# A vision block on one core: another order of the work on all five engines, and turn 3's sums on GpSimd

### What does this kernel compute?

```python
def reference(x, cls_tok, ...):                 # x: 4 x 64 x 64 x 64, f32
    h = _L0_tok_ref(x, ...)                     # weights per pixel (1x1, bn, relu, 1x1), then 9 taps of 3x3 summed
    h = concatenate([cls_tok, h], axis=1)       # 4 x 4097 x 64
    h = h + _L0_attn_ref(_layernorm(h), W_Q, W_K, W_V)
    h = h + _L0_ffn_ref(_layernorm(h), Wg, bg, W1, b1, W2, b2)
    return h
# tok:  out = einsum('bckhw,bkhw->bchw', patches, wdyn)          (9 products, summed)
# attn: Q, K = xpos_rope(x @ W_Q), xpos_rope(x @ W_K); ret = (Q K^T) * gamma**(n-m), n >= m; out = ret @ (x @ W_V)
# ffn:  mask = the 2 best of 8 gates; h = gelu(x @ W1 + b1); y = h @ W2 + b2; out = sum over experts of y * mask
```

### What does the change do?

Turn 3's tap products are summed by GpSimd instead of TensorE. GpSimd's sums of a turn are issued as one, four and three (a body before: two of the last turn, three, three), with the norms' powers between. VectorE's gates are cut into `logits` (the two operations that read PSUM) and the rest; rotation, folds, products, `finish`, `f1_low`, `probs`, `states` and the gates follow in another order, and `carried` and `attended` close the body in place of opening the next one. ScalarE's copies and TensorE's transposes, scores, state and attention matmuls are moved to match, q's transpose ahead of k's. In the head the scores, the state and the attention of turn 2 are done before the main loop begins.

```diff
--- before.py
+++ after.py
@@ -185,7 +185,7 @@
         FIRST_PE = 5
 
         def pool_adds(q):
-            return (TAPS - 1) * max(q - 3, 0)
+            return (TAPS - 1) * max(q - 2, 0)
 
         BODIES = range(-2, LAST + 2)
         block = ctx.enter_context(nc.Block())
@@ -284,7 +284,7 @@
             rsqrt(0, 0)
 
             def adds(q, lo, hi):
-                if is_turn(q, 4):
+                if is_turn(q, 3):
                     for a in range(lo, hi):
                         add(q, a)
 
@@ -292,16 +292,19 @@
             rsqrt(1, 0)
             rsqrt(1, 1)
             rsqrt(0, 2)
+            adds(3, 1, 9)
             rsqrt(0, 3)
-            adds(4, 1, 7)
+            adds(4, 1, 3)
+            rsqrt(1, 2)
+            adds(4, 3, 9)
             for f in range(1, LAST + 2):
-                if is_turn(f + 1):
+                adds(f + 4, 1, 2)
+                if is_turn(f + 1, 3):
                     rsqrt(1, f + 1)
-                adds(f + 3, 7, 9)
-                adds(f + 4, 1, 4)
+                adds(f + 4, 2, 6)
                 if is_turn(f + 3):
                     rsqrt(0, f + 3)
-                adds(f + 4, 4, 7)
+                adds(f + 4, 6, 9)
 
 
         @block.scalar
...
@@ -421,24 +422,27 @@
             kt_out(1)
             qt_out(1)
             pz_out(1)
-            tap_out(2)
+            tap_out()
             square(1, 1)
             square(0, 2)
             f1_high(1)
             z_out(2)
             f2_high(1)
             f2_out(0)
-            for s in range(8):
+            for s in range(6):
                 gelu(0, s)
-            y_out(0)
             f2_out(1)
-            for s in range(4):
-                gelu(1, s)
-            tap_out(3)
+            gelu(0, 6)
             kt_out(2)
             qt_out(2)
-            for s in range(4, 8):
+            gelu(0, 7)
+            y_out(0)
+            for s in range(6):
                 gelu(1, s)
+            pz_out(2)
+            gelu(1, 6)
+            gelu(1, 7)
+            square(1, 2)
             square(0, 3)
 
             for f in range(1, LAST + 2):
@@ -450,34 +454,32 @@
                             if f > 1 or s > 7:
                                 gelu(f, s)
 
-                if is_turn(n):
-                    pz_out(n)
-                if is_turn(f - 1, 1):
-                    gelu(f - 1, 15)
-                gelus(0, 2)
                 if is_turn(t):
                     z_out(t)
-                gelus(2, 4)
-                if is_turn(n):
+                gelus(0, 1)
+                if is_turn(n, 3):
                     square(1, n)
-                gelus(4, 5)
+                gelus(1, 3)
                 if is_turn(f - 1, 1):
                     y_out(f - 1)
-                gelus(5, 8)
+                gelus(3, 7)
+                if is_turn(t):
+                    qt_out(t)
                 if is_turn(n):
                     f1_high(n)
-                gelus(8, 11)
                 if is_turn(t):
                     kt_out(t)
-                    qt_out(t)
+                gelus(7, 8)
                 if is_turn(m):
                     square(0, m)
                 if is_turn(n):
                     f2_high(n)
-                gelus(11, 14)
+                gelus(8, 14)
+                if is_turn(t):
+                    pz_out(t)
                 if is_turn(n):
                     f2_out(n)
-                gelus(14, 15)
+                gelus(14, 16)
 
 
         @block.tensor
@@ -539,8 +541,11 @@
                 rot_t(1, kr, t).then_inc(kt_ps, 1)
 
             def qt_mm(t):
-
                 pe.wait_ge(q_rot, t + 1)
+                if t > 0:
+                    pe.wait_ge(sin_mul, t)
+                else:
+                    pe.wait_ge(k_rot, 1)
                 rot_t(0, qr, t).then_inc(qt_ps, 1)
 
             def score_mm(t):
...
@@ -730,33 +734,37 @@
             gate_mm(1)
             f2_mm(0)
             qk_mm(2)
-            pe.wait_ge(gate_read, 2)
-            tap_mm(3, 0, 3)
             pe.wait_ge(tap_sb, 1)
-            for s in range(8):
+            for s in range(6):
                 w1_mm(0, s)
                 if s > 1:
                     w2_mm(0, s - 2)
-            w2_mm(0, 6)
-            w2_mm(0, 7)
             pe.wait_ge(f2_sb, 1)
             f2_mm(1)
-            for s in range(4):
-                w1_mm(1, s)
-            tap_mm(3, 3, 9)
+            w1_mm(0, 6)
+            w2_mm(0, 4)
             kt_mm(2)
             qt_mm(2)
-            for s in range(4, 8):
+            w1_mm(0, 7)
+            for e in range(5, 8):
+                w2_mm(0, e)
+            for s in range(3):
                 w1_mm(1, s)
             score_mm(2)
+            for s in range(3, 6):
+                w1_mm(1, s)
+            pe.wait_ge(gate_read, 2)
+            du_mm(2)
             w2_mm(1, 0)
+            pz_mm(2)
+            for s in range(6, 8):
+                w1_mm(1, s)
+            at_mm(2)
             w2_mm(1, 1)
-            pe.wait_ge(tap_sb, 2)
-            du_mm(2)
-            pz_mm(2)
+            z_mm(3)
 
             for f in range(1, LAST + 2):
-                n, t = f + 1, f + 2
+                n, t, m = f + 1, f + 2, f + 3
 
                 def w1(lo, hi):
                     if is_turn(f):
@@ -770,40 +778,39 @@
                             if f > 1 or e > 1:
                                 w2_mm(f, e)
 
-                w1(0, 2)
-                if is_turn(n):
-                    at_mm(n)
-                if is_turn(t):
-                    z_mm(t)
-                w1(2, 5)
+                w1(0, 3)
                 if is_turn(t):
                     qk_mm(t)
                 w2(f - 1, 6, 8)
-                w1(5, 8)
+                w1(3, 6)
                 if is_turn(f - 1):
                     yt_mm(f - 1)
-                w1(8, 11)
+                w1(6, 8)
                 if is_turn(n):
                     gt_mm(n)
+                if is_turn(t):
+                    qt_mm(t)
+                    kt_mm(t)
                 w2(f, 0, 3)
                 if is_turn(t):
-                    kt_mm(t)
-                    qt_mm(t)
+                    score_mm(t)
                 if is_turn(n):
                     gate_mm(n)
-                w1(11, 14)
-                if is_turn(t):
-                    score_mm(t)
-                w2(f, 3, 6)
+                w1(8, 11)
                 if is_turn(t):
                     pe.wait_ge(gate_read, n + 1)
                     du_mm(t)
+                w1(11, 14)
+                if is_turn(t):
+                    pz_mm(t)
+                w2(f, 3, 6)
                 if is_turn(n):
                     f2_mm(n)
-                w1(14, 15)
-                if is_turn(t):
-                    pz_mm(t)
-                w1(15, 16)
+                if is_turn(t):
+                    at_mm(t)
+                w1(14, 16)
+                if is_turn(m):
+                    z_mm(m)
 
 
         @block.vector
@@ -855,8 +862,8 @@
                 if q > 1 and b == 0:
                     if q == 2:
                         dve.wait_ge(first_ps, 1)
-                    elif q < 5:
-                        dve.wait_ge(tap_ps, TAPS * (q - 3) + 3 * di + 3)
+                    elif q == 3:
+                        dve.wait_ge(tap_ps, 3 * di + 3)
                     else:
                         dve.wait_ge(pool_sum, pool_adds(q - 2) + 3 * di + 2)
                 at = xt[q % 2][:, :, b, di, :]
@@ -957,22 +964,26 @@
 
             def carried(t):
                 dve.wait_ge(u_done, t)
+                dve.wait_ge(pz_ps, t + 1)
                 dve.scalar_tensor_tensor(u_car[:, :], u_in[:, CPT - 1, :], DECAY, du[:, CPT - 1],
                                          ALU.mult, ALU.add).then_inc(du_used, 1)
 
-            def gates(t):
+            def logits(t):
                 n = width(t)
                 dve.wait_ge(gate_ps, t + 1)
-                ps = mb[:, 2, 0:n * 16].rearrange("p (c e) -> p c e", e=16)
-                g, ge, left, one1, one2 = (gs[:, i, 0:n, :] for i in range(5))
-                best, pick = gm[:, 0, 0:n], gm[:, 1, 0:n]
-
-                def wide(a):
-                    return a.unsqueeze(2).broadcast_to([P, n, E])
-
+                ps, g = mb[:, 2, 0:n * 16].rearrange("p (c e) -> p c e", e=16), gs[:, 0, 0:n, :]
                 step(dve.tensor_tensor(g, ps[:, :, 0:E], bg_t.unsqueeze(1).broadcast_to([P, n, E]), ALU.add))
                 settled()
                 dve.tensor_tensor(g, g, ps[:, :, E:2 * E], ALU.add).then_inc(gate_read, 1)
+
+            def gates(t):
+                n = width(t)
+                g, ge, left, one1, one2 = (gs[:, i, 0:n, :] for i in range(5))
+                best, pick = gm[:, 0, 0:n], gm[:, 1, 0:n]
+
+                def wide(a):
+                    return a.unsqueeze(2).broadcast_to([P, n, E])
+
                 dve.wait_ge(gate_read, t + 1)
                 for one in (one1, one2):
```

(101 more changed lines are left out.)

### Where does the old version spend its time?

One profiled execution on the slowest core, in us unless ns is written; L12 is line 12 of the kernel. 1 busy time (PEld: TensorE's weight loads), 2 busy tenths in 40 slices (PEclk: granted clock), 3 DMA queues, 4 the chain that ended last, 5 costly groups with the idle time before them and its releaser, 6 DMA issues.

```text
span 528.6 us, 8622 instructions
## 1 busy us (share of the span) xinstructions
PE 458.6 (87%) x3224; PEld 282.9 (54%) x3224; DVE 417.3 (79%) x748; ACT 270.8 (51%) x498; POOL 208.2 (39%) x151
## 2 busy tenths in 40 slices
PE   4589479647998989898989898989898989999996
PEld 0225255434665656565656565656565556666552
DVE  0378593699899999999999999999999998564510
ACT  2331224205565647474646464656565646665653
POOL 2010200376373737374645555556464744110100
PEclk9678769858899999999999999999999999999999
DMA  8796001010101110211111110202020001010101
GB/s 298 255 416 174 0 1 62 1 61 1 63 20 63 21 63 20 63 21 63 20 62 23 31 52 18 67 9 74 1 83 1 20 1 21 1 20 1 22 20 21
DMA packets 26325, 29.55 MB, mean 56 GB/s; under 512 B 22284, under 2 KB 22668, under 8 KB 25644
## 3 DMA queue, kind: packets, MB, share of 16 engines
q1 hardware_dynamic: 25852, 28.71, 17.5%
q10 hardware_dynamic: 432, 0.30, 0.2%
HBM read 24.22 MB, written 4.79 MB: 55 GB/s over the span
## 4 chain that ended last, share of the span: by engine, by line
DVE 46%; PE 29%; issue 13%; POOL 8%; DMA 2%; ACT 1%; DVEq 0%; SPq 0%; POOLq 0%; ACTq 0%
PE yb L644 7%; DVE prod L866 7%; POOL h L278 5%; PE zb L628 4%; DVE qr L911 4%; DVE gs L980 4%; DVE f_t L885 3%; PE zb L629 3%; POOL st L270 3%; DVE gs L986 3%; DVE kr L911 3%; DVE sinm L899 3%; DVE prob L923 2%; DVE z2tok L846 2%; DVE xm L834 2%
## 5 line engine op out<-in xcount | busy, mean ns | idle before, releaser
L278 POOL TENSOR_TENSOR h<-h,prod 128x512 f32<-128x512 f32 x91 | 132.5, 1456 | 109.5 <-DVE prod L866 103.2
L368 ACT ACTIVATE hid<-zb 128x512 f32<-128x512 f32 (+1 forms) x264 | 138.5, 586 | 36.8 <-PE yb L644 20.9
L644 PE MATMUL yb<-hid,w_t 128*64 128x512 f32 (+1 forms) x528 | 124.6, 596 | 0.0
L270 POOL TENSOR_TENSOR st<-st,neghalf 128x8 f32<-128x8 f32 (+1 forms) x34 | 53.6, 1577 | 170.0 <-DVE st L840 170.0
L628 PE MATMUL zb<-f_t,w_hi 128*128 128x512 f32 (+1 forms) x264 | 113.8, 431 | 1.3 <-issue 0.7
L629 PE MATMUL zb<-f_t,w_lo 128*128 128x512 f32 (+1 forms) x264 | 104.1, 395 | 0.0
L866 DVE TENSOR_TENSOR prod<-xt,wd 128x768 f32<-128x768 f32 x96 | 91.1, 985 | 0.8 <-DMA wd<-wdd 0.8
L628 PEld LDWEIGHTS zb<-f_t,w_hi 128*128 128x128 f32 x264 | 50.3, 190 | 27.8 <-ACT hid L368 16.1
L644 PEld LDWEIGHTS yb<-hid,w_t 128*64 128x64 f32 x528 | 34.0, 136 | 55.1 <-issue 44.4
L359 ACT ACTIVATE f_t<-mb 64x512 fp32r<-64x512 f32 (+1 forms) x33 | 19.2, 581 | 82.9 <-PE mb L489 78.8
L629 PEld LDWEIGHTS zb<-f_t,w_lo 128*128 128x128 f32 x264 | 50.5, 191 | 7.3 <-issue 0.2
(11 more groups left out here) (121 smaller groups left out, 693.3 us busy)
## 6 DMA issues: line engine op xcount, KB each, us to landing
xt<-xs SPq DMA_DIRECT2D x16, 792.0 KB, 4.3
out<-o_t SPq DMA_DIRECT2D x32, 128.0 KB
ximg<-x SPq DMA_DIRECT2D x2, 1024.0 KB, 7.0
ximg<-x SPq DMA_DIRECT2D x1, 2048.0 KB, 8.7
cos_t<-tabcos SPq DMA_DIRECT2D x1, 1792.0 KB, 13.9
sin_t<-tabsin SPq DMA_DIRECT2D x1, 1792.0 KB, 17.5
wd<-wdd SPq DMA_DIRECT2D x8, 144.0 KB, 3.2
wdd<-wsb SPq DMA_DIRECT2D x4, 144.0 KB
```

The source lines that it names most:

```text
L270: pool.tensor_tensor(st[i][:, 2, 0:w], st[i][:, 1, 0:w], neghalf[:, 0:w], ALU.pow).then_inc(rstd[i], 1)
L278: pool.tensor_tensor(acc, prod[:, 0] if a == 1 else acc, prod[:, a], ALU.add).then_inc(pool_sum, 1)
L368: act.activation(hid[:, s % 8, 0:w], zb[h % 3][:, 0:w], ACT.Gelu).then_inc(hid_sb, 1)
L644: last = pe.matmul(y[D * b:D * b + D, 0:w], w2_t[:, e * D:e * D + D], hid[:, (nb * e + b) % 8, 0:w], start=False, stop=e == E - 1)
```

### How long did it take before?

| | |
|---|---|
| median of 3 runs | 532.93 us (532.16 to 534.01) |
| profiled execution: time, span | 530.38 us, 528.6 us |
| busy: TensorE, VectorE, ScalarE, GpSimd | 458.6 (87%), 417.3 (79%), 270.8 (51%), 208.2 (39%) us |
| in 265 to 317 us (52 us): TensorE, VectorE, ScalarE, GpSimd | 47.85, 49.71, 29.82, 28.49 us |
| in 450 to 475 us (25 us): TensorE, VectorE, ScalarE, GpSimd | 25.00, 16.05, 15.90, 3.27 us |
| mean of one, 160 to 450 us: product L866 | 952 ns |
| the same: z2tok and ztok, both L846 | 1354 and 684 ns |
| the same: folds qr and kr, both L911 | 1660 and 1178 ns |
| mean of a GpSimd sum L278, whole kernel | 1456 ns |
| VectorE's wait for attention (PE L609), 160 to 450 us | 7.0 us in 11 times |

### Did it help?

Change in run time: -4.2%.

The kernel after takes 510.58 us (median of 4 runs, 509.96 to 510.88) against 532.62 us before; the ratio is 0.958, 95% interval 0.956 to 0.9601. The profiled execution has a span of 509.0 us against 528.6.

What follows compares the result with a forecast made beforehand. The prediction took VectorE, held by GpSimd's sums, to set the turn above TensorE's 24.7 us. Its sum: 532.9 us less 20 for eleven turns and 4 for the head, tail unchanged, gives 509 us, range 501 to 524.

Steps and rivals of the forecast that it cites:

- TensorE's own work: Main loop: TensorE alone needs 24.7 us of the 27.16 us turn; VectorE with GpSimd adds the other 2.5.
- About 4 us of holding: Old turn: VectorE operations waiting on GpSimd sums lose about 4 of 26.6 us; 1.5 to 2 us remains after.
- VectorE's 24.5 us: New turn in the main loop: VectorE needs about 24.5 us once five sums stand beside reads of PSUM.
- 0.6 us of new waiting for du: New turn, before states: VectorE perhaps waits 0.6 us more, for du.
- a turn of 25.3 us: Main loop: the turn becomes 25.3 us, 1.85 us less, eleven times, for 20 us.
- 26.6 us of work: Old turn: the 26.6 us of which about 4 us are lost to holding.
- The head: Before the steady turns: TensorE gives up turn 3's nine tap sums, turn 2's scores and attention come earlier; 4 us gained.
- the count against it: Head: turn 3's norm waits for eight GpSimd sums, set against TensorE's relief; no separate size, 4 us gained in all.
- The tail: End of the kernel: it is TensorE's alone and stays as it was, no gain or loss.
- The way to a slower kernel: Main loop: late sums hold three operations a full microsecond each, du and gates add 2; turn 28, kernel 542 us; slower 0.09.
- the three late sums: New turn: GpSimd's three sums behind the last product, said to meet the next product, ztok and the centring.

### Why was the prediction right, and where its terms were off?

The kernel was forecast to fall from 532.9 to 509 us (range 501 to 524), because VectorE set the turn and lost time to GpSimd's sums; it came to 510.58 us.

**The main cause.** In the old order GpSimd's sums of the tap products held five VectorE operations with two SBUF inputs in each turn: the two folds (the last step of the rotation of q and k), z2tok (the scaling of the second norm) and two steps of the gates. That was 4.05 us in a turn of 27.16 us, in which TensorE alone needs 24.7. In the new order three of the sums run beside operations that read PSUM, three operations are held, for 2.7 us, and the turn is 25.47 us. This was shown from both sides. With three sums put back beside the gates, and nothing else changed, the new kernel took 531.1 us, 20.5 us of the 22 gone. With seven of eight sums cut to an eighth of their width the old order took 494.5 us and the new one 498.7: with the collisions nearly gone the new order has no gain. The granted clock has no part in the turn; it is 1.00 in the steady turns of both kernels.

**TensorE's own work, put at 24.7 us a turn.** Right for the old order: with short sums it measured 24.69 us. The new order of TensorE costs 0.23 us more, 24.92, with short sums as well as in the turn after the last products; the forecast took the same floor for both.

**About 4 us of holding, of which 1.5 to 2 were to stay.** The first is right; the second was mis-sized. Ztok (the scaling of the first norm) is held for 0.95 us, one centring for 1.0, z2tok for 0.70: 2.7 us. The places were named rightly, but for the product, which was not held: a sum waited for it instead.

**VectorE's 24.5 us, 0.6 us of new waiting for du (the change of the attention state) before the states, and a turn of 25.3 us.** The two terms add up to 25.1 and not to 25.3. Measured are 25.2 us of VectorE's work, as more holding stayed, and 0.28 us of waiting for du. The one term was 0.7 us too low and the other 0.3 too high, so what adds up to 25.1 came to 25.47, near the 25.3 that was written. The old turn's 0.6 us of waiting for the attention is gone, as the forecast, which starts from 26.6 us of work, had taken it.

**The head, put at 4 us.** Mis-sized: 2.4 us by the second body of the main loop. The step that failed is the count against it, which named the wait of turn 3's norm for its eight sums; VectorE did not wait for those. It waited 6.76 us for turn 4's sums instead, six of which took 8.94 us in a row, and behind it TensorE stood 11.95 us for z2tok. So of 5.2 us gained at the first body 2.8 were lost again. The clock took part in this, by how much is open: from 66 to 132 us its mean is 0.69 of full speed, where the kernel before had 0.78. Turn 3 on GpSimd is worth its place: with its sums on TensorE again the kernel took 515.4 us, as they delay turn 2's scores by 4.0 us, and the second body then comes 2.1 us later than in the kernel before. So the moved scores and attention of turn 2, which the forecast counted on, gain nothing in the head without it.

**The tail, put at nothing.** It lost 1.5 us. TensorE's distance between the result transposes of the last two turns went from 12.95 to 13.96 us, and one turn kept the 0.23 us. With the sums short the two orders show the same 12.95 and 13.96 us, so the sums are not the cause. That it is the new order of w1 and w2 was not tried alone.

**The closeness of 509 to 510.58 is in part luck.** Term by term the traces give 18.8 us for the turns, where 20 were forecast, 2.4 for the head instead of 4, and 1.5 lost in the tail: 19.6 us, which from 532.9 leads to 513. The medians lie 22.0 us apart because the profiled execution before took 530.38 us, 2.2 less than its median.

**The way to a slower kernel that the forecast named** was that the three late sums hold a product, ztok and a centring, with 2 us of waiting for du and gates. Two of the three holds came, at 1 us each; of the waiting only the 0.28 us for du.

**Is the wait of TensorE for the gates a cause?** It was not: it was the place where VectorE's lateness showed. Moving that transpose behind the attention matmuls in the old kernel brought the wait there (2.56 us for probs, the weighted scores), made VectorE wait up to 3.77 us for the attention through ScalarE's queue, and the granted clock was 0.86 from 400 to 450 us, where it had been 1.00; the kernel took 565.4 us. Cutting the gates in two, so that the states go first, is a real but smaller part: with the gates in one piece the new kernel took 519.3 us and a turn 26.06.

### What carries over to other kernels?

Look for one operation with two lengths in the trace. Where VectorE's long ones lie beside GpSimd's reads of SBUF, give GpSimd its time beside VectorE's reads of PSUM and reductions, and take the holding that goes times the turns as a first estimate of the gain, down to the next engine's own turn: here 1.35 us of holding went, with 0.3 us of waiting, and the turn fell by 1.69. That floor can be measured, by making the sums short, before the order is touched: here it was 24.7 us, and the new order still stands 0.8 us above it, 0.23 of them from its own order on TensorE.

### What did the runs show of the hardware?

- The power on GpSimd takes 1.64 us on 8 elements a partition, both inputs in SBUF, and holds nobody: a product with two SBUF inputs beside it (254.60 us, 0.95 us long) had its usual length, as had the gate steps beside the power in the old order (0.22 us each). It can be held itself: twice in the head of the new kernel, begun while a product ran, it took 2.35 and 2.42 us. A sum of 1.3 us holds such an operation for up to 1.1 us.
- Between a sum and such an operation, who is first decides. A sum issued into two products in a row took 1.92 us instead of 1.27, and the two products their usual 1.82; ztok issued into a sum took 1.63 us instead of 0.68. The Trainium skill, page "SBUF — State Buffer", section "Who interferes with whom", says so too: issue order decides who blocks.
- An operation that is held costs a hold once, however short it is: a gate step of 0.23 us took 1.20. Three sums beside a chain of such steps cost 1.86 us, two holds, as the first sum waited for a product; the three beside ztok and a centring cost 1.99 us, two holds as well. So the count of holds sets the price here, not the length of what is held.
- TensorE's granted clock was low where it stood idle, but not behind every wait. From 103 to 119 us, around idle stretches of 7.1 us (before) and 7.5 and 11.95 us (after), its mean was 0.50, the level of 1.2 GHz, in both kernels. In the old kernel with the later transpose, behind waits of 2.55 and 2.56 us in two turns running, the same 16 matmuls took 1.09 us once and 1.65 us the next time.
